# An adaLN block with a mixture of experts on one core: the shared network of six batches in tiles between the routed units

## The chip, the cores and the metric

The kernel runs on one core of a Trainium2 chip. The time is the device time of one execution in microseconds; it is the slowest core's, and there is only one. PE is the matmul engine, ACT the engine of activations, DVE and POOL are the two elementwise engines, and SP issues most transfers.

## The reference

x has 8 batches of 512 tokens with 128 channels. Modulation vectors come from a small product of a conditioning vector per batch. The block is attention (16 heads of 8 channels, binarized weights) and a feed-forward part, each with a layer norm that is modulated ahead and a gate behind:

```python
h = _layernorm(x) * (1 + ca) + sa
x = x + ga * attention(h)
h = _layernorm(x) * (1 + cb) + sb
x = x + gb * ffn(h)

def ffn(x):          # I = 256, E = 8 experts, the best 2 of each token
    shared = (silu(x @ shared_gate.T) * (x @ shared_up.T)) @ shared_down.T
    probs = sigmoid(x @ router_w.T + routing_bias)
    scores, indices = top_k(probs, 2); scores /= sum(scores)
    routed = sum over a token's 2 experts of score * expert(x)
    return shared + routed
```

An expert has the same form as the shared network, with weights of its own. Everything is in float32 outside of the attention's products.

## The kernel before, in words

The attention runs batch by batch and isn't touched. As each batch's second layer norm and router are done, POOL writes a record of each token (128 channels, score, home row) into a DRAM table sorted by expert: eight indirect DMAs of 128 rows a batch (scatter, `scatter_rows` at L733; two for each of a batch's four row tiles). DVE computes the rows ahead of that (`assign_rows`, with PE's `ranks`). The router and the ranks of the last batch, B_LAST, are done only while units are running already.

*Routed units.* The table is worked off in 43 units: 16 early pairs (256 rows each), which need only what was scattered ahead of the last batch, 12 late pairs, and 15 singles (128 rows). In step i of one loop PE does the up products of unit i (unit_up, L1764: four of 128 columns a row tile, in a pair four of 256), transposes the rows of unit i+2 (unit_T, L1752) and does the down products of unit i-2 (unit_dn, L1778). ACT does the silu (L966), copies the transposed rows (L961) and scales the result by the score (unit_y, L972). DVE copies the expert's weights (unit_weights, L1358), multiplies silu and up product (unit_act, L1344) and takes the home rows out of the records (unit_rows, L1339). SP loads the rows (load_unit, L622), and POOL sends the result to its home rows in DRAM by indirect DMA (send_unit, L794: two for a pair, one for a single). Rings are eight units deep.

*Around the last batch.* POOL does the scatter of batch 6, eight in a row, ahead of the last batch's rstd and modulation (modulate2, L719 and L724), and the scatter of batch 7, eight in a row, ahead of the send of unit 4. SP writes padding rows behind the end of each expert's region (pad_regions, L630), four at unit 13 and four at unit 14, and the late units' loads wait for it and for the scatters. DVE does the tables of the late units in five parts, late_tables, in steps 7 to 11.

*The shared network.* Its up products (shared_up, L1719, two halves j of a batch) have the silu on ACT (L948) and the product on DVE (shared_act, L1310) behind them, then the down products (shared_dn, L1729). Batches 0 to 2 go ahead of the units, with their gated sum into x1 on DVE (shared_sum, L1318 and L1321). Batches 3 to 7 follow the units: PE, ACT and DVE work on them while SP loads the two routed results of each batch (L652) in the order 3, 0, 4, 1, 5, 2, 6, 7. DVE finishes each batch (finish and finish_first): adds the two results (L1404), adds the shared network's down product (L1422, batches 3 to 7 only), multiplies by the gate (L1409) and adds to x1 (L1410); SP stores it (L655).

The order of every engine is written out by hand in its own block; waits are on semaphores that count.

## Time and profile before

| | us |
|---|---|
| median of 3 runs | 681.5 |
| lowest and highest | 673.94 and 687.77 |
| profiled execution | 677.96 |
| its span on the core | 676.2 |

Over the span PE is busy 615.7 us (91%), DVE 506.5 (75%), ACT 404.3 (60%), POOL 258.5 (38%). A time in the rows is the start in us from the span's beginning, then the busy time, the engine, the kernel's line, the operation, the tile written and the tiles read, and how often; in brackets stands the idle time ahead of it and what ended it. A line in a window gives its length and then for each engine the busy time and the number of records.

### The profile page before, as it was taken

How to read it: one execution, taken by the hardware profiler on the slowest of the kernel's cores; microseconds unless marked ns; L12 is line 12 of the kernel's file. 1: busy time of each engine (PE TensorE's matmuls, PEld its weight loads, DVE VectorE, ACT ScalarE, POOL GpSimd, SP SyncE). 2: the span in 40 equal slices, each digit the busy share in tenths (PEclk: the TensorE clock that was granted, in tenths of full speed). 3: DMA queues.
4: the chain of work that ended last, by engine and by line, in shares of the span. 5: the costliest groups of instructions: out<-in, count | busy, mean ns of one | idle time of the engine just before them, and what ended most of it. 6: DMA issues, size and time to landing. Idle time of an engine off the chain costs nothing.

```text
span 676.2 us, 10640 instructions
## 1 busy us (share of the span) xinstructions
PE 615.7 (91%) x3453; PEld 289.2 (43%) x3453; DVE 506.5 (75%) x1064; ACT 404.3 (60%) x790; POOL 258.5 (38%) x309
## 2 busy tenths in 40 slices
PE   5979999999999999999999999999999749886994
PEld 2332333333333333423333333232378638776863
DVE  5649888889989888888998888988376644333468
ACT  2136777687686777777778777678726224433520
POOL 4212022233462351444336234035245655565510
PEclk9669999999999999999999999999999959997998
DMA  3523132222332224222232122112612223221163
GB/s 102 150 54 98 52 90 89 66 72 66 93 93 65 80 71 130 76 84 78 74 94 75 64 68 90 41 37 77 187 35 57 67 75 102 70 60 56 51 240 135
DMA packets 49612, 56.87 MB, mean 84 GB/s; under 512 B 9833, under 2 KB 38795, under 8 KB 49556
## 3 DMA queue, kind: packets, MB, share of 16 engines
q1 hardware_dynamic: 43928, 46.26, 23.7%
q0 software_dynamic: 4320, 8.47, 3.7%
q10 hardware_dynamic: 1308, 1.46, 0.8%
q8 instruction: 28, 0.46, 0.3%
q14 instruction: 28, 0.23, 0.1%
HBM read 38.36 MB, written 17.92 MB: 83 GB/s over the span
## 4 chain that ended last, share of the span: by engine, by line
PE 67%; DVE 12%; ACT 6%; issue 5%; DMA 3%; SPq 3%; another core or an unknown queue 3%; POOL 1%; ACTq 0%; DVEq 0%; POOLq 0%
PE pv L1584 15%; PE st L1573 15%; PE mx L1558 14%; PE mx L1764 6%; DVE neg_max L1054 6%; PE st L1778 3%; PE misc L1451 3%; PE mx L1719 2%; PE misc L1478 2%; ACT pt L848 2%; PE st L1729 2%; PE misc L1484 1%; DMA even_qk<-k_parts 1%; DVE stats_sb L1003 1%
## 5 line engine op out<-in xcount | busy, mean ns | idle before, releaser
L848 ACT ACTIVATE pt<-st 128x512 f32<-128x512 f32 x496 | 282.2, 598 | 106.3 <-PE st L1573 97.5
L1054 DVE TENSOR_REDUCE neg_max<-mx 128x2 f32<-128x1024 f32 x248 | 294.3, 1215 | 51.7 <-PE mx L1558 48.4
L1584 PE MATMUL pv<-pt,vs 128*32 128x512 f32 x1024 | 136.4, 605 | 0.3 <-ACT pt L848 0.3
L733 POOL DMA_INDIRECT routed<-rec,row_u x64 | 63.8, 997 | 134.0 <-PE pv L1584 115.2
L1573 PE MATMUL st<-even_qk 74*128 74x512 bf16 x256 | 88.6, 387 | 5.0 <-DMA even_qk<-m_rows 2.7
L794 POOL DMA_INDIRECT results<-qs,home_u x71 | 71.7, 1010 | 52.2 <-ACT qs L972 27.4
L1573 PE MATMUL st<-qs,ks 74*128 74x512 bf16 x240 | 81.4, 383 | 1.8 <-ACT pt L848 1.1
L1558 PE MATMUL mx<-even_qk 72*128 72x512 bf16 x240 | 74.4, 392 | 6.5 <-DMA even_qk<-k_parts 3.1
L1558 PE MATMUL mx<-ks,qs 72*128 72x512 bf16 x256 | 76.5, 380 | 2.8 <-DVE neg_max L1054 2.5
L434 POOL TENSOR_TENSOR qk_r<-qk_f,qk_parts 128x512 f32<-128x512 f32 x15 | 17.4, 1163 | 110.0 <-DVE qk_parts L426 109.9
L1344 DVE TENSOR_TENSOR vs<-vs,mx 128x512 f32<-128x512 f32 (+1 forms) x29 | 17.2, 593 | 48.9 <-ACT vs L966 24.6
L1573 PEld LDWEIGHTS st<-even_qk 74*128 74x128 bf16 x256 | 20.7, 98 | 74.1 <-ACT pt L848 52.0
L1573 PEld LDWEIGHTS st<-qs,ks 74*128 74x128 bf16 x240 | 18.9, 98 | 67.5 <-ACT pt L848 51.6
L1764 PE MATMUL mx<-vs,pt 128*128 128x256 f32 (+1 forms) x224 | 45.9, 348 | 1.4 <-issue 0.9
L966 ACT ACTIVATE vs<-mx 128x512 f32<-128x512 f32 (+1 forms) x43 | 22.7, 527 | 40.4 <-PE mx L1764 29.0
L972 ACT ACTIVATE qs<-st,ks 128x128 f32<-128x128 f32 x71 | 23.2, 370 | 37.1 <-remote 22.7
L1584 PEld LDWEIGHTS pv<-pt,vs 128*32 128x32 f32 x1024 | 20.1, 108 | 52.9 <-issue 38.5
L1558 PEld LDWEIGHTS mx<-even_qk 72*128 72x128 bf16 x240 | 22.2, 100 | 38.3 <-DVE neg_max L1054 11.5
L1764 PEld LDWEIGHTS mx<-vs,pt 128*128 128x128 f32 x224 | 36.6, 196 | 4.3 <-issue 1.5
L1558 PEld LDWEIGHTS mx<-ks,qs 72*128 72x128 bf16 x256 | 23.8, 98 | 31.0 <-DVE neg_max L1054 7.8
L1752 PE MATMUL pv<-ident,ks 128*128 128x128 f32 x71 | 15.9, 288 | 23.0 <-ACT vs L961 16.1
L1764 PE MATMUL mx<-vs 128*128 128x256 f32 (+1 forms) x120 | 27.5, 379 | 0.0
(212 smaller groups left out, 784.5 us busy)
## 6 DMA issues: line engine op xcount, KB each, us to landing
even_qk<-q_parts SPq DMA_DIRECT2D x48, 96.0 KB
qs<-q_parts SPq DMA_DIRECT2D x48, 96.0 KB
ks<-k_parts SPq DMA_DIRECT2D x48, 96.0 KB
even_qk<-k_parts SPq DMA_DIRECT2D x42, 96.0 KB
ks<-routed SPq DMA_DIRECT2D x28, 130.0 KB
q_parts<-qk_parts SPq DMA_DIRECT2D x21, 128.0 KB
k_parts<-qk_parts SPq DMA_DIRECT2D x7, 384.0 KB, 2.4
x_in<-L_attn_x SPq DMA_DIRECT2D x8, 256.0 KB
```

The costliest lines, as they stand in the source:

```text
L733: pool.indirect_dma_start(out=routed_dram, out_offset=bass.IndirectOffsetOnAxis(ap=row_u[:, k, t:t + 1], axis=0), in_=rec[b.par][:, k, t, ...
L794: pool.indirect_dma_start(out=result_dram, out_offset=bass.IndirectOffsetOnAxis(ap=home_u[:, slot, h:h + 1], axis=0), in_=y_u[slot][:, h, ...
L848: act.activation(pt[n % 2][:, hh, :], score_bank(b, n, hh), ACT.Exp, scale=SCALE).then_inc(exp_done, 1)
L966: act.activation(silu_u[u % 2][:, 0:halves(u) * I], up_bank(u, 0), ACT.Silu).then_inc(silu_ready, 1)
L972: last = act.activation(y_u[u % RING][:, h, :], y_bank(u)[:, h, :], ACT.Copy, scale=xu[u % RING][:, h, C:C + 1])
L1054: dve.tensor_reduce(neg_max[g % 2][:, hh, 2 * half:2 * half + 2], mx_bank[half][:], AX_X, ALU.max, negate=True).then_inc(mx_free, 1)
L1451: last = pe.transpose(misc[:, t * P:(t + 1) * P], src(t), ident[:])
L1558: last = pe.matmul(mx_bank[half][:, t, :], qs[b.par][0:PROD, h, q0:q0 + P], ks[b.par][0:PROD, h, :], start=True, stop=True)
L1573: pe.matmul(score_bank(b, n, hh), ks[b.par][0:STACK, h, j * P:(j + 1) * P], qs[b.par][0:STACK, h, :], start=True, stop=True).then_inc(st_f ...
L1584: last = pe.matmul(pv_bank[32 * hh:32 * (hh + 1), :], vs[b.par][:, j, HG * g + hh, :], pt[n % 2][:, hh, :], start=(n % Y_SLOTS == 0), stop ...
L1764: last = pe.matmul(up_bank(u, m // IC)[:, m % IC * rows:(m % IC + 1) * rows], w_unit[u % WRING][:, m * P:(m + 1) * P], xuT[u % 2][:, 0:row ...
L1778: last = pe.matmul(y_bank(u)[:, h, :], act_u[u % ARING][:, first:first + P], w_unit[u % WRING][:, 2 * I + j * C:2 * I + (j + 1) * C], star ...
```

## The change: what it does

FIRST_SHARED goes from 3 to 2, so only batches 0 and 1 of the shared network are ahead of the units. Batches 2 to 7 are cut into 24 tiles of 128 tokens, one in each of the steps 3, 4, 6 to 15 and every second step from 16 to 38. In such a step PE does the tile's up products (tile_up, L1782 of the changed kernel) behind the unit's, and its down products (tile_dn, L1790) behind those of unit i-2; between the two ACT does tile_silu and DVE tile_act. All of a tile's products lie in the one bank misc. DVE gates the tile and adds it to x1 (tile_sum) at the start of the next step.

The scatter of batch 6 is spread: one of its records tiles behind each of the four silus of batches 0 and 1, one behind rstd, three behind modulate2. Its completion is waited for only ahead of the send of unit 1. The scatter of batch 7 goes in twos ahead of the sends of units 5 to 8. Padding is written two at a time at units 13 to 16. The ranks and rows of the last batch are done in step 5 (before: 6), late_tables in steps 6 to 10. In the tail, results come in the order of the batches; POOL adds the two results of batches 0 to 6 (sums_ready), and DVE multiplies by the gate and adds to x1; for batch 7 it does the sum too.

```diff
-FIRST_SHARED = 3
+FIRST_SHARED = 2
+TILE_STEPS = (3, 4) + tuple(range(6, EARLY_PAIRS)) + tuple(range(EARLY_PAIRS, UNITS))[0:24:2]
...
+        silu_t = [qk_f[i][:, 0:I] for i in range(2)]
+        act_t = [qk_f[i][:, I:2 * I] for i in range(2)]
+        gated_t = hT[:, 0:C]
...
-                if u == 13:
-                    pad_regions(range(0, E // 2))
-                if u == 14:
-                    pad_regions(range(E // 2, E))
+                if EARLY_PAIRS - 3 <= u <= EARLY_PAIRS:
+                    first = 2 * (u - EARLY_PAIRS + 3)
+                    pad_regions(range(first, first + 2))
...
-            for b in OUT_ORDER:
+            for b in range(B):
                 for k in range(K_TOP):
                     sp.dma_start(results[b][k], result_v[:, k, b]).then_inc(results_loaded[b], 16)
...
-            scatter(B_LAST.plus(-1))
+            for i in range(IC * FIRST_SHARED):
+                pool.wait_ge(s_silu, i + 1)
+                scatter(B_LAST.plus(-1), range(i, i + 1))
             rstd(mv2, ve2, var2_ready, rstd2, rstd2_ready, stats2_ready, B_LAST)
-            rows_scattered(B_LAST.plus(-1))
+            scatter(B_LAST.plus(-1), range(IC * FIRST_SHARED, IC * FIRST_SHARED + 1))
             modulate2(B_LAST)
+            scatter(B_LAST.plus(-1), range(IC * FIRST_SHARED + 1, K_TOP * TT))
...
             for u in range(UNITS):
-                if u == 4:
-                    scatter(B_LAST)
+                if u == 1:
+                    rows_scattered(B_LAST.plus(-1))
+                if 5 <= u < 5 + TT:
+                    scatter(B_LAST, range(K_TOP * (u - 5), K_TOP * (u - 4)))
                 send_unit(u)
+
+            for b in range(B - 1):
+                pool.wait_ge(results_loaded[b], 16 * K_TOP)
+                pool.tensor_tensor(results[b][0], results[b][0], results[b][1], ALU.add).then_inc(sums_ready, 1)
...
+            def tile_silu(q):
+
+                act.wait_ge(s_full, IC * FIRST_SHARED + q + 1)
+                act.activation(silu_t[q % 2], misc[:, 0:I], ACT.Silu).then_inc(s_silu, 1)
...
                 if i < UNITS:
                     unit_silu(i)
+                if i in TILE_STEPS:
+                    tile_silu(tile_at(i))
                 if i + 2 < UNITS:
                     unit_xT(i + 2)
...
+            def tile_act(q):
+
+                dve.wait_ge(s_silu, IC * FIRST_SHARED + q + 1)
+                dve.tensor_tensor(act_t[q % 2], silu_t[q % 2], misc[:, I:2 * I], ALU.mult).then_inc(s_act, 1)
+
+            def tile_sum(q):
+
+                done = FIRST_SHARED + q
+                row = tile_of(q)
+                dve.wait_ge(s_down, done + 1)
+                dve.wait_ge(s_out, done)
+                dve.tensor_tensor(gated_t, misc[:, 0:C], gb_bc[:, row // TT, :], ALU.mult).then_inc(s_gated, 1)
+                dve.wait_ge(s_gated, done + 1)
+                dve.tensor_tensor(x1[:, row, :], x1[:, row, :], gated_t, ALU.add).then_inc(s_out, 1)
...
-            shared_act(2, 1)
+            layer_norm2(B_LAST)
             shared_sum(1)
-            layer_norm2(B_LAST)
             for u in range(2):
                 unit_rows(u)
-            shared_sum(2)
             for i in range(UNITS):
                 ahead = i + 2
+                if i - 1 in TILE_STEPS:
+                    tile_sum(tile_at(i - 1))
...
                 unit_act(i)
+                if i in TILE_STEPS:
+                    tile_act(tile_at(i))
                 if ahead < UNITS:
                     unit_rows(ahead)
...
-                if i == 6:
+                if i == 5:
                     assign_rows(B_LAST, use(B_LAST, "rank_last"))
-                if i in (7, 8, 9, 10, 11):
-                    late_tables(i - 7)
+                if i in (6, 7, 8, 9, 10):
+                    late_tables(i - 6)
...
+            def tile_up(q):
+
+                if q == 0:
+                    pe.wait_ge(misc_free, use(B_LAST, "lg_last") + 1)
+                else:
+                    pe.wait_ge(s_gated, FIRST_SHARED + q)
+                if q == TILE_STEPS.index(6):
+                    pe.wait_ge(misc_free, use(B_LAST, "rank_last") + 1)
+                for m in range(2 * IC):
+                    last = pe.matmul(misc[:, m * P:(m + 1) * P], shared_w[:, m, :], h2T[:, tile_of(q) * P:(tile_of(q) + 1) * P],
+                                     start=True, stop=True)
+                last.then_inc(s_full, 1)
+
+            def tile_dn(q):
+
+                pe.wait_ge(s_act, IC * FIRST_SHARED + q + 1)
+                for j in range(IC):
+                    last = pe.matmul(misc[:, 0:C], act_t[q % 2][:, j * P:(j + 1) * P], shared_down[:, j, :],
+                                     start=(j == 0), stop=(j == IC - 1))
+                last.then_inc(s_down, 1)
...
-            shared_up(2, 0)
-            shared_up(2, 1)
+            unit_T(0)
             shared_dn(1)
-            unit_T(0)
-            shared_dn(2)
             unit_T(1)
...
-            shared_up(FIRST_SHARED, 1)
-            for j in range(IC):
-                shared_up(FIRST_SHARED + 1, j)
-            shared_dn(FIRST_SHARED)
-            for b in range(FIRST_SHARED + 2, B):
-                for j in range(IC):
-                    shared_up(b, j)
-                shared_dn(b - 1)
-            shared_dn(B - 1)
```

PE's order in steps 3 and 4, the first two with a tile, began like this before (mx are the units' up products, pv the transposes, st the units' down products; the router's row ends step 2):

```order
L1520 MATMUL misc<-router_T,h2T_now 128x8 x4
L1764 MATMUL mx1<-vs1,pt1 128x256 x4
L1752 MATMUL pv<-ident,ks1 128x128 x2
L1778 MATMUL st1<-vs1 128x128 x4
L1764 MATMUL mx0<-vs0,pt0 128x256 x4
L1752 MATMUL pv<-ident,ks1 128x128 x2
L1778 MATMUL st0<-pt1 128x128 x4
```

After the change the same two steps read as follows (the line numbers are those of the changed kernel):

```order
L1515 MATMUL misc<-router_T,h2T_now 128x8 x4
L1755 MATMUL mx1<-vs1,pt1 128x256 x4
L1782 MATMUL misc<-h2T,shared_w 128x128 x4
L1743 MATMUL pv<-ident,ks1 128x128 x2
L1769 MATMUL st1<-vs1 128x128 x4
L1790 MATMUL misc<-shared_down,qk_f0 128x128 x2
L1755 MATMUL mx0<-vs0,pt0 128x256 x4
L1782 MATMUL misc<-h2T,shared_w 128x128 x4
L1743 MATMUL pv<-ident,ks1 128x128 x2
L1769 MATMUL st0<-pt1 128x128 x4
L1790 MATMUL misc<-shared_down,qk_f1 128x128 x2
```

Each step has gained four up products and, behind the unit's down, two products that read the tile's act (in qk_f).

POOL's order from the scatter of batch 6 to its end was this (rec0 holds the records of batch 6, rec1 those of batch 7, results are the sends):

```order
L733 DMA routed<-rec0,row_u 33920x130 x8
L677 TENSOR_SCALAR ve2<-mv2 128x4
L679 TENSOR_TENSOR rstd2<-ve2,minus_half 128x4
L719 TENSOR_TENSOR ln2<-ln2,mod_now1 128x512
L724 TENSOR_TENSOR rec1<-ln2,mod_now1 128x4x128 x2
L726 COPY rec1<-home 128x8
L728 TENSOR_SCALAR home<-home 128x8
L794 DMA results<-qs1,home_u 8192x128 x8
L733 DMA routed<-rec1,row_u 33920x130 x8
L794 DMA results<-qs1,home_u 8192x128 x63
```

Now it is this, to the engine's end:

```order
L738 DMA routed<-rec0,row_u 33920x130 x4
L682 TENSOR_SCALAR ve2<-mv2 128x4
L684 TENSOR_TENSOR rstd2<-ve2,minus_half 128x4
L738 DMA routed<-rec0,row_u 33920x130
L724 TENSOR_TENSOR ln2<-ln2,mod_now1 128x512
L729 TENSOR_TENSOR rec1<-ln2,mod_now1 128x4x128 x2
L731 COPY rec1<-home 128x8
L733 TENSOR_SCALAR home<-home 128x8
L738 DMA routed<-rec0,row_u 33920x130 x3
L803 DMA results<-qs1,home_u 8192x128 x10
L738 DMA routed<-rec1,row_u 33920x130 x2
...
L803 DMA results<-qs1,home_u 8192x128 x55
L816 TENSOR_TENSOR qs1<-qs1 128x512 x4
L816 TENSOR_TENSOR ks1<-ks1 128x512 x3
```

Of batch 6's eight scatters four stand behind the last batch's rstd now, those of batch 7 come in twos between sends, and seven sums of 128x512 stand at the end.

## Rows read from the trace of the kernel before

**Rows 1.** Timeline of POOL, ACT and PE around the first unit, and PE's last down matmul.
```profile
484.41 1.08 POOL L733 DMA_INDIRECT routed<-rec,row_u  x1 [11.90 <-DVE row_u L1134]
...
495.92 1.33 ACT L948 ACTIVATE pt<-mx 128x512 f32<-128x512 f32 x2 [4.78 <-remote]
...
497.30 1.98 PE L1719 MATMUL mx<-h2T,shared_w 128*128 128x512 f32 x4 [0.67 <-DVE pt L1310]
...
503.13 1.89 PE L1764 MATMUL mx<-vs 128*128 128x256 f32 x8
...
641.65 0.61 PE L1778 MATMUL st<-vs 128*128 128x128 f32 x4
```

**Rows 2.** Timeline of PE, two pairs in a row.
```profile
561.12 1.89 PE L1764 MATMUL mx<-vs,pt 128*128 128x256 f32 x8
...
563.96 1.89 PE L1764 MATMUL mx<-vs,pt 128*128 128x256 f32 x8
```

**Rows 3.** Timeline of PE, a single and the next one's up.
```profile
628.58 1.06 PE L1764 MATMUL mx<-vs 128*128 128x128 f32 x8
629.48 0.27 PE L1752 MATMUL pv<-ident,ks 128*128 128x128 f32 x1
629.59 0.61 PE L1778 MATMUL st<-pt,vs 128*128 128x128 f32 x4
630.03 1.06 PE L1764 MATMUL mx<-vs 128*128 128x128 f32 x8
```

**Rows 4.** Windows: length, busy of PE, PEld, DVE, ACT, POOL, clock, DMA share, GB/s.
```profile
529.00:560.00 31.00, 17.10 (x83) 13.65 (x82) 15.22 (x58) 7.01 (x20) 19.41 (x20) 0.78 0.25 74
560.00:577.00 17.00, 17.00 (x108) 15.38 (x108) 6.75 (x16) 7.71 (x21) 11.19 (x12) 1.00 0.38 104
646.60:661.00 14.40, 14.40 (x70) 9.35 (x69) 11.80 (x19) 2.99 (x5) 0.00 (x0) 1.00 0.93 329
```

**Rows 5.** Timeline of POOL (first and last of fourteen) and SP at the padding.
```profile
527.88 0.96 POOL L733 DMA_INDIRECT routed<-rec,row_u  x1 [2.55 <-DVE row_u L1134]
...
544.75 0.97 POOL L794 DMA_INDIRECT results<-qs,home_u  x1 [0.30 <-issue]
...
529.88 11.54 SPq L630 DMA_DIRECT2D routed<-pad_row  x4
```

**Rows 6.** Timeline of POOL (first and last of six sends) and ACT, late pairs.
```profile
580.38 1.02 POOL L794 DMA_INDIRECT results<-qs,home_u  x1 [2.81 <-ACT qs L972]
...
586.80 1.01 POOL L794 DMA_INDIRECT results<-qs,home_u  x1 [0.30 <-issue]
...
589.11 0.63 ACT L972 ACTIVATE qs<-st,ks 128x128 f32<-128x128 f32 x2 [3.52 <-remote]
...
599.26 0.63 ACT L972 ACTIVATE qs<-st,ks 128x128 f32<-128x128 f32 x2 [3.46 <-remote]
```

**Rows 7.** Timeline of SP and DVE, first load of results to the last sum.
```profile
646.66 1.76 SPq L652 DMA_DIRECT2D qs<-results  x4
...
650.03 0.69 DVE L1404 TENSOR_TENSOR qs<-qs 128x512 f32<-128x512 f32 x1 [1.27 <-DMA qs<-results]
...
673.07 0.69 DVE L1410 TENSOR_TENSOR x<-x,ks 128x512 f32<-128x512 f32 x1
```

**Rows 8.** Timeline of ACT and DVE in the single of rows 3.
```profile
629.68 0.38 ACT L966 ACTIVATE vs<-mx 128x256 f32<-128x256 f32 x1 [0.52 <-issue]
...
630.09 0.42 DVE L1344 TENSOR_TENSOR vs<-vs,mx 128x256 f32<-128x256 f32 x1 [0.18 <-ACT vs L966]
```

**Rows 9.** Timeline of POOL and DVE side by side, and one late-table part.
```profile
503.63 1.27 POOL L719 TENSOR_TENSOR ln<-ln,mod_now 128x512 f32<-128x512 f32 x1 [5.67 <-DVE ln L1011]
...
504.32 1.12 DVE L1321 TENSOR_TENSOR x<-x,pt 128x512 f32<-128x512 f32 x1
...
528.43 0.38 DVE L1230 CAST end_row<-next_row 128x8 int32<-128x8 f32 x1
...
530.32 0.17 DVE L1163 CAST padded<-padded_i 128x8 f32<-128x8 int32 x1
```

97 lines of the change are left out of this document (29 added, 68 removed).

## The prediction

> **What bounds the kernel now.** I read the windows of busy time first, then the timelines of PE, ACT, POOL and DVE in the same stretches, and the waits last. The profiled execution took 677.96 us; its span is 676.2, so 1.76 lie around it. The median of the three runs is 681.5. The attention part runs to about 497 us and isn't touched. Three stretches remain.
>
> First the start of the routed units: PE works on the shared network of batch 2 from 497.30 and reaches the first unit at 503.13 [rows 1]. Ahead of that, at 495.92, stands a silu of ACT that was 4.78 us idle for something the profile calls remote, though its matmuls had been done; POOL had begun a run of eight scatters at 484.41, 1.27 apart.
>
> Second the units, 503.13 to the last down matmul at 641.65 [rows 1], 138.5 us. Where nothing holds it, PE spends 2.84 us on a pair (two starts of the up matmuls, 561.12 and 563.96 [rows 2]) and 1.45 on a single (628.58 to 630.03 [rows 3]). 28 pairs and 15 singles are 79.5 + 21.8 = 101.3; h2's transposes, router logits and ranks of the last batch I put at 1.7 more, an estimate: 103. The other 35.5 us are holds. Of them 529 to 560 has the most: 83 PE records at 18 a pair (8 for up, 2 transposes, 8 for down; 108 records in the 17.00 us after it are just six pairs) are 4.6 pairs or 13.1 us of 31.0, so 17.9 lost [rows 4]. There POOL ran fourteen indirect DMAs back to back, 527.88 to 544.75, and SP took 11.54 us over its first four padding writes [rows 5]. Of the other 17.6, 1.8 is an up product of batch 3 ahead of the last down (twice the columns of a single's 0.90). The rest comes in a rhythm: POOL sends six results in a row, 580.38 to 586.80, ACT's copy of y is then 3.52 us late, and the next one so late comes 10.15 us later [rows 6], after three pairs that need 8.5. So 1.7 us is lost in each such period. What I read from this: while POOL issues indirect DMAs without a gap, PE's completions reach the others late. The trace shows that only as coincidence.
>
> Third the tail: last down matmul to first load of results 5.0 us, and 29.5 from that load (646.66) to the end. DVE is busy until 673.76 there; it starts when the first results land at 650.03 and does acts of the shared network, sums, gates and residuals [rows 7]. The loads themselves are done by about 661: DMA is 93% busy up to there [rows 4].
>
> **The change part by part.**
>
> *Start.* Gone ahead of the first unit are shared_up(2) and shared_dn(2): what is left after 497.3 on PE is one down (16 records, four times a single's 0.44 [rows 3], 1.8) and two transposes with their copies, 0.4: the first unit at 499.5, 3.6 us earlier. The scatters now stand one behind each silu, four of the eight, and three more behind modulate2; no run of eight is left. If ACT's 4.78 goes with it, I estimate that about half of it, 2.3, shows on PE (other late work covers the rest), so the bounds are -3.6 and -5.9. Since no more than two scatters follow each other there, I stand near the second: **-5.0**.
>
> *Tiles between the units.* A tile is four 128-column up products and two down ones. A single's up is the same four: 628.58 to 629.48, 0.90; a single's down is the same two: 629.59 to 630.03, 0.44 [rows 3]. So a tile costs PE 1.34 us, and 24 of them **+32.2**. PE had no idle time in steps without a hold, so nothing hides this.
>
> *The wait inside a step.* tile_dn waits for tile_silu (ACT) and tile_act (DVE) of its own step. In the trace up ends at 629.64, silu runs 0.38 from 629.68, act 0.42 from 630.09 to 630.51 [rows 8]: with 0.1 back to PE about 1.0 us. Queued behind it on PE is the next unit_up, so all units wait. In a single PE has one transpose and a down between, 0.11 + 0.44 [rows 3], so about 0.5 shows, and 0.6 where ACT's copy of a transpose stands ahead. In a pair it has twice that, 1.1: hidden. Six of the 24 tiles lie in singles: **+3.6**; ends 0 and 24 x 1.0. tile_up waits for the previous tile's gate product, which DVE does at the start of the step while PE does the unit's up: hidden, unless DVE is late.
>
> *DVE's tables beside tiles.* The last batch's five parts of late tables (about 2.1 us each, 528.43 to 530.49 [rows 9]) now meet steps with tiles. DVE needs 6.75 us for six pairs in 560 to 577 (108 PE records), 1.13 each [rows 4]; a tile adds act 0.42 and two small products that I put at 0.25 each, between a cast and that act. 1.13 + 0.92 + 2.1 = 4.1 against a step of 2.84 + 1.34 = 4.18. It just fits, so only the order costs (tile_sum stands behind the tables): 0.3 a step, **+1.5**; ends 0 and 5 x 2.1.
>
> *Scatter of batch 7 and padding.* Eight scatters in one block become two ahead of each send of units 5 to 8; eight padding writes in two steps become two in each of four. The 17.9 us goes as a block. But two scatters and two sends are 4 x 1.27 = 5.1 us in a step of 4.18, so POOL falls behind by 0.9 in each of four steps, and runs of some six remain there. I give each the price of a run of six, 1.7: **6.8** remain.
>
> *The other holds.* POOL's sends were 2 x 1.27 = 2.54 in a pair's 2.84, 89%: once it was late it stayed late and sent in bursts. With a tile it is 2.54 in 4.18, 61%; in singles with every second step tiled, 2.54 in 4.24. A backlog now empties within two steps. I take these holds as gone; the ends for all holds together are 1 and 29 (below).
>
> Unit stage: 103 + 32.2 + 3.6 + 1.5 + 6.8 = 147.1 against 138.5, **+8.6**.
>
> *Between units and loads.* 5.0 us today, in which two shared_up of batch 3 stood ahead of the last down matmul's send. PE is free now: **-0.8**, an estimate between 0 and -1.3: y's copy, a send and the load's issue in a row, with nothing of the shared network between.
>
> *Tail.* PE's work for five batches, DVE's ten acts and five adds of the down product are gone; the sum of the two results goes to POOL for seven batches. A loads' bound: 14.4 us to the landing of the last results (646.6 to 661.0 [rows 4]), three DVE operations of batch 7 at 0.72 (2.2), and 2.4 from DVE's last end to the end of the span [rows 7]: 19.0. The other end is POOL and DVE taking turns: 3.4 to the first landing, seven times 1.27 + 0.69 + 0.69 = 18.6, 2.2 and 2.4: 26.6. In the trace, POOL's 128x512 product took 1.27 us, and a DVE addition of that size that lay across it 1.12 where the same size takes 0.69 [rows 7, 9]: slowed, not stopped for its whole length. By that a batch costs DVE 0.72 + 1.12 and a gap, 1.88: 3.4 + 1.3 + 7 x 1.88 + 2.2 + 2.4 = 22.4. I take it: **-7.1** against 29.5 (ends -10.5 and -2.9).
>
> A rule bears on this: the Trainium skill, page "SBUF — State Buffer", section "Who interferes with whom", says that a DVE instruction with two SBUF inputs contends with a GpSimd instruction that reads SBUF, and that the shared port is held for a whole instruction while the other blocks. By this rule the tail would be 26.6. The trace's 1.12 is 0.43 above 0.69, between no contention and a full block of 1.27; the fourth rival below is that case.
>
> Sum: -5.0 + 8.6 - 0.8 - 7.1 = -4.3, so 677.96 - 4.3 = **673.7 us**, 1.1% under the median. About 2% (667.9 to 695.1) is what a measurement of this kernel can tell from no change.
>
> **The rivals.**
> 1. Every hold goes. POOL is at 61%, no long run is left, and holds shrink to 1 us; ACT's early wait goes whole (-5.9) and the tail is landing-bound (19.0). Units 103 + 32.2 + 3.6 + 1.5 + 1 = 141.3, +2.8; sum -5.9 + 2.8 - 0.8 - 10.5 = -14.4: 663.6. For it: in 560 to 577 PE is busy 17.00 of 17.00 with sends going on [rows 4]. Against: the four steps with scatters overload POOL by the sum above.
> 2. Slower: the rhythm of holds stays, and each now hits the wait inside the step. A hold makes ACT 3.5 us late [rows 6]; PE could cover half of it, but stands at tile_dn with only 1.1 us of work, so 2.4 show in steps with a tile (24 of 43) and 1.7 elsewhere: 2.1 on average. 14 periods of three units: 29.3. Units 169.6, +31.1; sum +18.2: 696.2. It becomes slower than 2% from holds of 28.2 us, and slower than before from 11.1. For it: the rhythm shows where neither scatters nor padding ran [rows 6]. Against: POOL's share falls.
> 3. The padding doesn't come free by being spread: the slow SP (2.9 us a write) rather than POOL's run sets when the late units load, and PE waits 17.9 there as before. Units 103 + 37.3 + 17.9 = 158.2, +19.7; sum +6.8: 684.8. Against: those writes lay beside POOL's run of fourteen [rows 5], and that run is broken up.
> 4. POOL and DVE take turns in the tail, 26.6: 677.9.
>
> **How the numbers follow.** Forecast 0.40, with its own range 668 to 682 (holds 2 to 14, tail 21 to 24). Rival 1 0.25, rival 2 0.12, rival 3 0.10, rival 4 0.13. Faster by over 2%: most of rival 1 and the low edge of the forecast, 0.28. Slower by over 2%: rival 2 and the far side of rival 3, 0.14. Within: 0.58. The range that leaves two in ten out goes from rival 1's, 662, to between rivals 3 and 2, 692.
>
> **What would show it.** First unit's up 5 us earlier and no ACT idle of 4 us before it; a step of a tiled pair 4.2 us from up to up, of a tiled single 3.3 to 3.4; no PE gap of 9 us near the padding, and gaps of 1 to 2 us in the four steps with scatters; POOL's sends in twos with gaps; in the tail DVE waiting for POOL's sums, and 22 us from first load to end. Tiled pair steps of 5 us or over, or ACT waits of 3 us recurring every third unit, would make it wrong on the slow side; a stage of units under 142 us on the other.

## The result

The changed kernel takes 692.16 us at the median of 10 runs, the kernel before 679.94 at the median of 10: a ratio of 1.0175, 95% interval 1.0127 to 1.0223. The ratio leaves out executions that came out more than 1.5% above the fastest of their kernel. The changed kernel is slower; whether by more than 2% the interval doesn't settle. Forecast were 673.7 us and a range of 662 to 692; the time came out on the other side of the kernel before, and outside the range by 0.2 us. The profiled execution took 688.66 us with a span of 686.9, 10.7 more than before.

The windows of the changed kernel, from the first unit's up to the last down, from there to the first load of results, and to the end (columns as in [rows 4]):

```profile
497.90:656.40 158.50, 142.19 (x996) 132.13 (x997) 92.08 (x276) 66.85 (x182) 85.55 (x85) 0.97 0.21 59
656.40:662.10 5.70, 0.68 (x4) 0.49 (x4) 0.00 (x0) 0.73 (x2) 3.30 (x4) 0.94 0.02 0
662.10:686.90 24.80, 0.00 (x0) 0.00 (x0) 16.18 (x17) 0.00 (x0) 11.06 (x7) 0.50 0.72 254
```

The units take 158.5 us where they took 138.5; the way to the first load 5.7 (5.0); the tail 24.8 (29.5). In the middle stretch PE is busy for 142 of 158.5 us, so 16 us of it are idle. The timeline at the stretch's ends, with PE's first shared_up ahead of it:

```profile
484.17 1.98 PE L1712 MATMUL mx<-h2T,shared_w 128*128 128x512 f32 x4
...
493.39 0.60 ACT L961 ACTIVATE pt<-mx 128x512 f32<-128x512 f32 x1 [2.01 <-PE mx L1712]
...
497.89 1.97 PE L1755 MATMUL mx<-vs 128*128 128x256 f32 x8 [0.53 <-ACT vs L977]
...
656.40 0.68 PE L1769 MATMUL st<-vs 128*128 128x128 f32 x4
```

The silu ahead of the first unit waits for its own matmuls again, 2 us and not 4.78 [rows 1], and the first unit's up comes at 497.89, 5.2 us earlier than before. The last down starts at 656.40, 14.8 us later. In the kernel before PE's first shared_up stood here:

```profile
483.93 1.98 PE L1719 MATMUL mx<-h2T,shared_w 128*128 128x512 f32 x4
```

Counted from there, the first unit comes after 13.7 us instead of 19.2.

A pair with a tile, from one up to the next, on PE (L1782 is tile_up, L1743 the transposes, L1769 the unit's down, L1790 tile_dn):

```profile
568.58 1.89 PE L1755 MATMUL mx<-vs,pt 128*128 128x256 f32 x8
570.31 1.05 PE L1782 MATMUL misc<-h2T,shared_w 128*128 128x128 f32 x8
571.20 0.38 PE L1743 MATMUL pv<-ident,ks 128*128 128x128 f32 x2
571.42 1.06 PE L1769 MATMUL st<-vs 128*128 128x128 f32 x8
572.32 0.69 PE L1790 MATMUL misc<-shared_down,qk_f 128*128 128x128 f32 x4
572.84 1.89 PE L1755 MATMUL mx<-vs,pt 128*128 128x256 f32 x8
```

There is no gap: tile_dn finds its input ready. The step takes 4.26 us against 2.84 [rows 2], so a tile costs 1.42. A single with a tile:

```profile
641.81 1.06 PE L1755 MATMUL mx<-vs 128*128 128x128 f32 x8
642.71 1.06 PE L1782 MATMUL misc<-h2T,shared_w 128*128 128x128 f32 x8
643.60 0.27 PE L1743 MATMUL pv<-ident,ks 128*128 128x128 f32 x1
643.71 0.61 PE L1769 MATMUL st<-pt,vs 128*128 128x128 f32 x4
644.69 0.71 PE L1790 MATMUL misc<-shared_down,qk_f 128*128 128x128 f32 x4 [0.37 <-DVE qk_f L1344]
645.24 1.06 PE L1755 MATMUL mx<-vs 128*128 128x128 f32 x8
```

Here PE stands 0.37 us at tile_dn and the step takes 3.43 against 1.45 [rows 3], 1.98 more. Three places stand out beside these two patterns. The first is step 4: ACT, DVE and PE, with the last batch's router between the units.

```profile
513.11 1.28 ACT L883 ACT_TABLE_LOAD   x1
514.41 0.23 ACT L883 ACTIVATE probs<-logits 128x32 f32<-128x32 f32 x1
514.65 1.28 ACT L982 ACT_TABLE_LOAD   x1
515.95 0.60 ACT L982 ACTIVATE vs<-mx 128x512 f32<-128x512 f32 x1
...
516.45 0.29 DVE L1352 TENSOR_TENSOR hT<-misc,gb_bc 128x128 f32<-128x128 f32 x1
...
516.79 1.16 PE L1782 MATMUL misc<-h2T,shared_w 128*128 128x128 f32 x8 [2.12 <-DVE hT L1352]
```

The router's logits need another table on ACT, and silu needs its own back (1.28 us each). DVE's choice of experts waits for the first of these loads (probs, at 514.41), and behind it in DVE's queue stands tile_sum of the tile before (516.45), for which tile_up waits 2.12 us with the whole of PE's queue behind it. The step took 7.73 us. The granted clock from 514 to 521 was 0.79 on the mean, and products behind the wait ran longer: the unit's down took 1.86 instead of 1.06. The second is the last batch's scatters, with POOL's first and last DMA of a run and then ACT, DVE and PE:

```profile
536.69 1.00 POOL L803 DMA_INDIRECT results<-qs,home_u  x1 [2.43 <-ACT qs L988]
...
545.69 0.96 POOL L738 DMA_INDIRECT routed<-rec,row_u  x1 [0.30 <-issue]
...
543.90 0.60 ACT L982 ACTIVATE vs<-mx 128x512 f32<-128x512 f32 x1 [5.31 <-remote]
548.23 0.38 ACT L973 ACTIVATE qk_f<-misc 128x256 f32<-128x256 f32 x1 [3.73 <-remote]
...
548.65 0.42 DVE L1344 TENSOR_TENSOR qk_f<-qk_f,misc 128x256 f32<-128x256 f32 x1 [3.43 <-ACT qk_f L973]
...
549.12 1.23 PE L1790 MATMUL misc<-shared_down,qk_f 128*128 128x128 f32 x4 [6.94 <-DVE qk_f L1344]
550.14 2.91 PE L1755 MATMUL mx<-vs,pt 128*128 128x256 f32 x8
```

POOL issues eight indirect DMAs back to back. ACT's silu of the unit, whose matmuls ended at 540.2, comes at 543.90; the tile's silu, with matmuls ended at 541.1, at 548.23; DVE begins at 548.65, as that silu ends, and PE at 549.12, as DVE ends. PE lost 6.94 us there, and the up behind it took 2.91 us instead of 1.89. The third is step 1: POOL's modulation of the last batch beside DVE's copy of weights, which takes 1.64 where it takes 0.55 by itself, and PE's up of unit 2 that waits for DVE. The kernel before had a copy as slow in that place, and the act of unit 0 behind it:

```profile
505.37 1.62 DVE L1358 COPY pt<-even_qk 128x768 f32 x1
506.91 0.68 DVE L1344 TENSOR_TENSOR vs<-vs,mx 128x512 f32<-128x512 f32 x1
```

In the changed kernel that act begins at 503.90, 3.0 us earlier, while PE's first unit is 5.2 earlier; the rest is PE's wait. Its rows:

```profile
500.73 2.83 POOL L729 TENSOR_TENSOR rec<-ln,mod_now 128x512 f32<-128x512 f32 x2
...
502.34 1.64 DVE L1381 COPY pt<-even_qk 128x768 f32 x1
503.90 0.67 DVE L1367 TENSOR_TENSOR vs<-vs,mx 128x512 f32<-128x512 f32 x1
...
504.72 1.96 PE L1755 MATMUL mx<-vs,pt 128*128 128x256 f32 x8 [1.61 <-DVE vs L1367]
```

The tail, with SP's first load, POOL's sums, and DVE's products and sums that lie beside them:

```profile
662.09 3.66 SPq L657 DMA_DIRECT2D qs<-results  x8
...
668.05 4.83 POOL L816 TENSOR_TENSOR qs<-qs 128x512 f32<-128x512 f32 x3 [1.26 <-DMA qs<-results]
...
671.68 1.74 DVE L1434 TENSOR_TENSOR qs<-qs,gb_bc 128x512 f32<-128x512 f32 x1
673.45 1.64 DVE L1435 TENSOR_TENSOR x<-x,qs 128x512 f32<-128x512 f32 x1
...
683.77 0.69 DVE L1435 TENSOR_TENSOR x<-x,ks 128x512 f32<-128x512 f32 x1
```

POOL needs 1.6 us for a sum (1.27 alone, [rows 9]), and DVE 1.63 to 1.75 for an operation that takes 0.69 [rows 7]. DVE ends at 684.46.

The next table has PE's time from one up to the next for steps 0 to 15, worked out from the starts in the timelines. A step without a tile takes 2.84, one with a tile 4.26, undisturbed.

```
step           0     1     2     3     4     5     6     7     8     9    10    11    12    13    14    15
before      1.94  2.67  3.72  2.92  2.84  3.03  3.04  2.92  2.84  3.41  4.26 14.85  5.71  3.85  2.84  2.84
after       2.03  4.80  3.72  4.34  7.73  3.45  4.44  4.26  5.63 11.85  5.28  4.64  4.26  4.26  4.26  4.26
e1 sums     2.02  4.80  3.73  4.34  7.66  3.50  4.44  4.26 10.09  5.58  4.26  7.03  4.26  4.26  4.26  4.26
e7 sends    2.02  4.80  5.41  4.34  8.18  2.97  4.53  4.26  9.74  4.26  9.81  6.57  4.26  4.26  4.26  4.26
e2 singly   2.02  4.81  3.73  4.34  7.93  3.22  4.56  8.96  6.35  4.26  4.27  6.36  4.26  6.02  4.26  4.27
e9 block    2.02  4.79  5.33  4.35  6.62  2.97  4.44 10.45  6.92  6.31  5.95  4.68  4.27  4.26  4.26  4.26
e13 gap .65 2.02  4.80  3.73  4.34  7.99  3.17  4.44  4.26  7.86  4.26  6.15  5.09  6.38  5.82  4.27  4.25
e14 gap 1.1 2.02  4.79  5.40  4.34  6.63  2.97  4.43  4.26  5.64  4.26  5.90  4.83  4.26  5.10  6.30  4.26
e3 router   2.02  4.81  3.73  2.92  2.84  4.22  5.33  4.25  9.29  6.48  4.26  7.21  4.26  4.27  4.26  4.26
```

Around the scatters the changed kernel lost 1.37 + 7.59 + 1.02 + 0.38 = 10.4 us (steps 8 to 11); the kernel before 17.9 (steps 9 to 13). How far such a loss varies by itself can be read from e1, e4, e7 and e8, whose edits lie behind these steps: 9.9, 9.9, 13.3 and 10.0 us. So a difference of 3 us here, from one trace each, shows nothing.

### The profile page after: what moved, and what is told of

It is laid out like the page before. It is cut to its first block, busy times and chain, and to the rows that moved or that the text cites. A ratio compares the mean times of both kernels' runs of the same rounds, so it can differ in the third digit from the quotient of the medians.

```text
span 686.9 us, 10985 instructions
## 1 busy us (share of the span) xinstructions
PE 613.9 (89%) x3597; PEld 300.9 (44%) x3597; DVE 519.3 (76%) x1110; ACT 408.0 (59%) x802; POOL 271.0 (39%) x316
## 4 chain that ended last, share of the span: by engine, by line
PE 66%; DVE 16%; ACT 5%; DMA 4%; issue 4%; another core or an unknown queue 1%; SPq 1%; POOL 1%; DVEq 1%; ACTq 0%; POOLq 0%
PE pv L1579 15%; PE st L1568 14%; PE mx L1553 13%; PE mx L1755 6%; DVE neg_max L1065 6%; PE st L1769 4%; PE misc L1446 2%; PE misc L1473 2%; PE misc L1782 2%; ACT pt L863 2%; PE misc L1790 2%; PE misc L1479 1%; DVE x L1435 1%; DMA even_qk<-k_parts 1%
## 5 line engine op out<-in xcount | busy, mean ns | idle before, releaser
L803 POOL DMA_INDIRECT results<-qs,home_u x71 | 73.2, 1032 | 68.9 <-ACT qs L988 51.3
L982 ACT ACTIVATE vs<-mx 128x512 f32<-128x512 f32 (+1 forms) x43 | 22.5, 523 | 62.4 <-PE mx L1755 52.9
L1367 DVE TENSOR_TENSOR vs<-vs,mx 128x512 f32<-128x512 f32 (+1 forms) x29 | 17.2, 592 | 22.0 <-ACT vs L982 14.9
L1782 PE MATMUL misc<-h2T,shared_w 128*128 128x128 f32 x192 | 25.6, 276 | 3.3 <-DVE hT L1352 3.2
L1782 PEld LDWEIGHTS misc<-h2T,shared_w 128*128 128x128 f32 x192 | 24.5, 192 | 5.3 <-DVE hT L1352 4.5
```

The lines of the kernel that those rows point to most:

```text
L803: pool.indirect_dma_start(out=result_dram, out_offset=bass.IndirectOffsetOnAxis(ap=home_u[:, slot, h:h + 1], axis=0), in_=y_u[slot][:, h, ...
L982: act.activation(silu_u[u % 2][:, 0:halves(u) * I], up_bank(u, 0), ACT.Silu).then_inc(silu_ready, 1)
L1782: last = pe.matmul(misc[:, m * P:(m + 1) * P], shared_w[:, m, :], h2T[:, tile_of(q) * P:(tile_of(q) + 1) * P], start=True, stop=True)
```

## The experiments

Each is compared with the changed kernel or the kernel before, as its expectation says. The median of the kernel before lay between 674.9 and 679.9 us from one series to the next, so medians of different series can't be set against each other to a few us. By ratio to the kernel before in their own series, e1 to e4 lie at 1.019 to 1.023, and the changed kernel at 1.0175: none of the four is measurably faster as a whole. What a mend is worth is read from its stage in one trace. First four that each mend or undo one thing in the changed kernel.

**e1: the tail's sums on DVE.**

```diff
-            for b in range(B - 1):
-                pool.wait_ge(results_loaded[b], 16 * K_TOP)
-                pool.tensor_tensor(results[b][0], results[b][0], results[b][1], ALU.add).then_inc(sums_ready, 1)
...
-                if b < B - 1:
-                    dve.wait_ge(sums_ready, b + 1)
-                else:
-                    dve.wait_ge(results_loaded[b], 16 * K_TOP)
-                    linked(dve.tensor_tensor(r, r, results[b][1], ALU.add))
+                dve.wait_ge(results_loaded[b], 16 * K_TOP)
+                linked(dve.tensor_tensor(r, r, results[b][1], ALU.add))
```

> The changed kernel, but in the tail DVE adds the two results of every batch itself, and POOL does none of the seven sums. Theory (POOL and DVE take turns in the tail: in the changed kernel a DVE operation that meets a POOL sum takes 1.63 to 1.75 us instead of 0.69, and a sum 1.6): DVE then needs 24 operations of 0.72 or less, 17.2 us, after the first results; first load to end 3.4 + 17.2 + 2.4 = 23.0 us against 24.8, so 1.8 us faster than the changed kernel. Rival (POOL's sums do take work off DVE, and the tail is bound by something else): DVE has 7 x 0.7 = 4.9 us more to do, 29.7 us, 4.9 slower.

Median 689.63 us. DVE's timeline, first batch and last operation:

```profile
666.12 0.69 DVE L1426 TENSOR_TENSOR qs<-qs 128x512 f32<-128x512 f32 x1 [8.95 <-DMA qs<-results]
...
682.45 0.69 DVE L1428 TENSOR_TENSOR x<-x,ks 128x512 f32<-128x512 f32 x1
```

First load at 662.80, end at 685.6: 22.8 us against 24.8. With seven operations more DVE ended earlier, as each takes 0.69 again. POOL's help cost 2 us: in the nine traces with its sums (the changed kernel, e2 to e4, e7 to e9, e13, e14) the tail took 24.6 to 25.4, in the two without (here and e10) 22.8 and 22.5.

**e2: the scatters one by one.** Two ahead of the send of unit 4, one ahead of each of units 5 to 10.

```diff
-                if 5 <= u < 5 + TT:
-                    scatter(B_LAST, range(K_TOP * (u - 5), K_TOP * (u - 4)))
+                if u == 4:
+                    scatter(B_LAST, range(0, 2))
+                if 5 <= u < 11:
+                    scatter(B_LAST, range(u - 3, u - 2))
```

> The changed kernel, but the last batch's eight scatters stand as two ahead of the send of unit 4 and one ahead of each of units 5 to 10, instead of two ahead of each of units 5 to 8. Theory (a run of POOL's indirect DMAs without a gap, of four or more, makes PE's completions late): no step has more than three to four in a row, so the waits of 1.1 and 6.9 us at PE near 535 and 549 go, with the slow clock behind the second: 8 to 9 us faster than the changed kernel. Rival A (the wait at 549 comes from SP's padding writes or the late tables, which are still there): it stays, within 2 us of the changed kernel. Rival B (the later end of the scatters delays the loads of the late units): a new PE wait for a load of rows at unit 16, as long as the one removed.

Median 690.3 us; 10.7 us lost in steps 7, 8, 11 and 13 (table): the loss began a step earlier, as the scatters do, and stayed. This is rival A's figure, but not its reason, since padding and tables stood where they were. My theory isn't tested by it: with the sends between them POOL still issued seven indirect DMAs without a gap (525.07 to 534.03), where I had meant no more than four. Rival B failed; no load of late rows was waited for.

**e3: no tiles in steps 3 and 4.** Two tiles go to steps 40 and 42 instead. Step 42's sum isn't added in this kernel, so one tile's DVE work of 0.6 us is left out.

```diff
-TILE_STEPS = (3, 4) + tuple(range(6, EARLY_PAIRS)) + tuple(range(EARLY_PAIRS, UNITS))[0:24:2]
+TILE_STEPS = tuple(range(6, EARLY_PAIRS)) + tuple(range(EARLY_PAIRS, UNITS))[0:28:2]
```

> The changed kernel, but no tiles in steps 3 and 4; two more stand at the end, in steps 40 and 42. Theory (tile 4 waits for a sum on DVE that stands behind the last batch's choice of experts, and that behind two table loads on ACT): PE's wait of 2.1 us at 516.8 goes, and 1.5 to 2 us of slow clock behind it; the two tiles cost 0.6 each more in singles, and may delay the last sends: 2 to 3 us faster than the changed kernel. Rival (the same chain holds the units themselves): the wait moves to the unit's down or up matmul of step 4 or 5, and the time is the same or 1 us longer.

Median 687.68 us. Steps 3 to 5 took 9.98 us instead of 15.52: 5.5 less, of which 2.8 is the two tiles' own work. So the meeting of tile and router costs 2.7, as the theory had it; a wait of 0.9 for DVE's marks remains in front of the ranks, and step 6 takes 0.9 more than in the changed kernel, which leaves 1.8.

**e4: in singles the tile's down one step later.**

```diff
-                if i in TILE_STEPS:
+                if i in TILE_STEPS and i < PAIRS:
                     tile_dn(tile_at(i))
+                if i - 1 in TILE_STEPS and i - 1 >= PAIRS:
+                    tile_dn(tile_at(i - 1))
...
-                if i - 1 in TILE_STEPS:
+                if i - 1 in TILE_STEPS and i - 1 < PAIRS:
                     tile_sum(tile_at(i - 1))
+                if i - 2 in TILE_STEPS and i - 2 >= PAIRS:
+                    tile_sum(tile_at(i - 2))
```

> The changed kernel, but in the singles (steps 28 to 38) a tile's down products stand one step later, and its sum on DVE too. Theory (in a single the trip from PE over ACT and DVE back to PE is not covered): the six waits of 0.4 to 0.8 us at tile_dn go, a tiled and an untiled single take 4.2 to 4.3 us together instead of 4.88, 3 to 3.5 us faster than the changed kernel. Rival (POOL's sends or ACT set the pace there, 2 x 1.29 us and 2.2 us for two singles): the waits move to the up or down matmul of the next unit, less than 1 us faster.

Median 688.7 us. PE, a tiled single and the next:

```profile
636.67 1.06 PE L1757 MATMUL mx<-vs,pt 128*128 128x128 f32 x8
...
639.01 1.06 PE L1757 MATMUL mx<-vs,pt 128*128 128x128 f32 x8
...
640.46 0.61 PE L1792 MATMUL misc<-shared_down,qk_f 128*128 128x128 f32 x4
640.91 1.06 PE L1757 MATMUL mx<-vs 128*128 128x128 f32 x8
```

No wait at tile_dn (640.46); the two steps took 4.24 us together, against 4.88. Where holds didn't intervene the theory's figure is right. But a wait of 2.67 us in front of a tile_up stands at 631.59, and steps 28 to 41 together took 34.4 us against 34.8: of the 3 to 3.5 us expected 0.4 came, the rival's figure.

Next, parts of the change alone, put into the kernel before.

**e5: spread scatters, spread padding, tables a step earlier, without tiles.** The edits are those lines of the change's diff.

> The kernel before with one part of the change alone: the last batch's scatters in twos ahead of the sends of units 5 to 8, padding two at a time at units 13 to 16, ranks and tables one step earlier. No tiles, tail and start as before. Theory (spreading moves the hold and shrinks it a little; what is gained stays below the loss by tiles): the stretch around the scatters loses 10 to 15 us instead of 17.9, so 3 to 8 us faster than the kernel before. Rival (without tiles POOL has 89% to do, so the spread scatters make a longer row of runs): the same as before or up to 4 us slower.

Median 675.95, a ratio of 0.9985 to before (0.9954 to 1.0016): no change that can be measured, the rival's figure. Steps 9 to 13 lost 13.7 us against 17.9, as the theory had it, but the whole did not follow. From first to last up the units took 131.6 us in the profile, 135.0 before. Against this, the changed kernel's 156.5 make the 24 tiles worth 24.9 us of the units' time, 1.04 each, less than the 1.42 to 1.98 that each takes in its step. The holds of the later units pay for the difference: in steps 16 to 41 e5 loses some 16 us to them, the changed kernel 2.3.

**e6: spread scatters of batch 6 alone.**

> The kernel before with another part alone: batch 6's scatters are spread as in the change (four behind silus, one behind rstd, three behind modulate2; completion waited for ahead of the send of unit 1). Three batches of the shared network stay ahead of the units. Theory (ACT's wait of 4.78 us ahead of the first unit comes from the run of eight): the wait goes, the first unit starts 1.5 to 2.5 us earlier, and the whole is as much faster. Rival (that wait is hidden behind PE's own work on batch 2, and the start's gain of 5.2 in the changed kernel is batch 2's absence alone): no change, first unit within 0.5 us of 503.1.

Median 676.27, ratio 1.0009 (0.9971 to 1.0048). ACT's wait went, but the first unit stood at 503.70, since PE had batch 2 to do anyway. The attention ahead ends up to 5 us earlier or later from trace to trace, so the start is better counted from PE's first shared_up: 19.2 us to the first unit in the kernel before, 18.4 here (485.27 to 503.70), 15.9 in e11 (486.47 to 502.32), which lacks batch 2 without this part, and 13.7 in every run with both. So the spread alone brings 0.8 us, batch 2's absence alone 3.3, and the spread another 2.1 once batch 2 is gone. The rival is right that PE's work hides the wait here, and wrong that the gain is batch 2's absence alone.

Then what a run of POOL's indirect DMAs does by itself. For units 16 to 27 of the changed kernel, sends are held back and issued together.

```diff
+            def together(u):
+                return 16 + (u - 16) // 2 * 2 + 1 if 16 <= u < 28 else u
...
-                hold(pool, yu_ready, u + 1)
+                hold(pool, yu_ready, together(u) + 1)
```

**e7: four in a row.**

> The changed kernel, but for units 16 to 27 POOL sends two units' results together (it waits for the second of them, then issues four indirect DMAs in a row). Where units 16 to 27 ran, the changed kernel has no hold at all. Theory (a hold needs a run of POOL's indirect DMAs without a gap, of more than three): holds appear in that stretch, with ACT idle for something remote, some 1 us in each of the six groups: 4 to 8 us slower than the changed kernel. Rival (holds come from scatters, padding or the unit's place, not from runs of sends): the stretch stays at 4.26 and 2.84 us a step.

Median 697.42 us. In POOL's timeline a group of four stands as meant (first and last):

```profile
596.30 0.98 POOL L807 DMA_INDIRECT results<-qs,home_u  x1 [4.83 <-ACT qs L992]
...
600.16 1.05 POOL L807 DMA_INDIRECT results<-qs,home_u  x1 [0.30 <-issue]
```

Yet all steps of that stretch took 2.84 or 4.26: four sends in a row hold nothing. The units took 10.1 us more, mostly elsewhere: 6.3 in steps 32 to 34, where the late sends made a run of eight (627.65 to 638.19) and step 32 took 7.60 instead of 3.4, and 4.6 in step 2 and at the scatters, ahead of anything that the edit touches.

**e8: six in a row** (3 in place of 2 in the lines above).

> As the run with sends by two, but three units and six indirect DMAs in a row. Theory: four groups, each with a hold of 1.7 to 3 us as behind the runs of six in the kernel before: 7 to 12 us slower than the changed kernel, more in a group than with four in a row. Rival (run length doesn't matter): steps of 4.26 and 2.84 us throughout.

Median 702.65 us. Three steps of the stretch were longer, by 0.5, 1.8 and 1.2 us, less than expected; the fourth group made a run of eight (631.11 to 641.40), with a step of 9.78. Of sends alone, then, four in a row cost nothing, six a little and eight much.

**e9: the scatters in one block**, as before, in the changed kernel.

> The changed kernel with one part undone: the last batch's eight scatters stand in one block ahead of the send of unit 4, as before. Padding stays in twos. Theory (the loss at the scatters is set by how many indirect DMAs POOL has to issue there, 8 + 2 a step, not by their pattern): PE loses 9 to 12 us around steps 7 to 11 as with twos (10.4) and with the single ones (10.7); within 3 us of the changed kernel. Rival (the spreading does shorten it): 15 us or more lost there, 5 us or more slower than the changed kernel.

Median 691.78 us; 13.0 us lost in steps 7 to 11 (table), 2.6 more than with twos, between the theory's 9 to 12 and the rival's 15. It lies within the 9.9 to 13.3 that the twos lost in five traces, so what the spreading is worth isn't shown; it isn't the reason for the slowdown.

**e13 and e14: gaps between sends and scatters.** As the pattern made no difference that shows and four sends were free, what was left of the theory was the gap. POOL clears an unused tile ahead of and behind each pair of scatters: its gap grows from 0.30 to 0.65 us with one clear and to 1.06 with two (shown here; e13 has `range(1)`).

```diff
+            def pause():
+                for _ in range(2):
+                    pool.memset(spare[:, spares[0], :], 0.0)
+                    spares[0] += 1
...
                 if 5 <= u < 5 + TT:
+                    pause()
                     scatter(B_LAST, range(K_TOP * (u - 5), K_TOP * (u - 4)))
+                    pause()
```

> The changed kernel, but POOL clears a small unused tile (128x440 bf16) ahead of each of the last batch's four pairs of scatters and behind it, so that no more than two of its indirect DMAs follow each other without other work between. Theory (runs of DMAs without a gap make PE's completions late): the loss in steps 8 to 11 falls from 10.4 to 6 us or less, though POOL has more to do. Rival (the loss comes from how much POOL has to issue there, or from the DMAs themselves): 9 us or more, plus what the clearing takes.

> As the run with the small gap, with two such clears at each place. Theory: the loss falls further, to 4 us or less. Rival: 10 us or more, larger than with the small gap.

POOL's timeline with the large gap:

```profile
533.13 0.96 POOL L740 DMA_INDIRECT routed<-rec,row_u  x1 [0.30 <-issue]
534.08 0.88 POOL L803 MEMSET spare<- 128x440 bf16 x2
535.14 1.11 POOL L811 DMA_INDIRECT results<-qs,home_u  x1 [0.17 <-issue]
```

With the small gap steps 8 to 13 still lost 10.0 us (692.18 at the median). With the large one steps 8 to 11 lost 3.6 us, and 2.9 more came in steps 13 and 14, where POOL sends what it has put off; 685.26 at the median, and no wait of ACT for something remote in this stretch. Together these 6.5 us still lie below the 9.9 to 13.3, and POOL did the same DMAs and more besides, so neither their number nor the padding makes the loss by itself; it followed how POOL's DMAs were spaced. How much is won is less clear: the units took 154.8 us against 156.5, and the ratio to the kernel before, 1.0108 (1.0049 to 1.0167), overlaps the changed kernel's.

Nor is it shown that a gap of this length is enough. In e1, as in e4, e7 and e8, POOL itself paused for 0.95 us or a little more between two runs of four, and ACT's silu still came late:

```profile
533.08 1.89 PE L1748 MATMUL mx<-vs,pt 128*128 128x256 f32 x8
...
533.72 0.96 POOL L738 DMA_INDIRECT routed<-rec,row_u  x1 [0.30 <-issue]
535.63 0.99 POOL L803 DMA_INDIRECT results<-qs,home_u  x1 [0.95 <-issue]
...
539.49 0.95 POOL L738 DMA_INDIRECT routed<-rec,row_u  x1 [0.30 <-issue]
...
539.25 0.60 ACT L978 ACTIVATE vs<-mx 128x512 f32<-128x512 f32 x1 [4.49 <-remote]
```

The unit's up ended at 534.97, within the pause; the silu began at 539.25, and step 8 took 10.09 us. Fours with a pause lost as much as eight without one; only the run with pairs and 1.06 us lost less.

Last, versions that put pieces together.

**e10: three mends.** DVE does the sums; tiles in steps 6 to 18 and every second one to 40; up at a step's end, down behind the next unit's up.

> The changed kernel with three mends: DVE does all sums of the tail, no tiles in steps 3 to 5 (they stand in steps 6 to 18 and in every second step up to 40), and a tile's up products stand at the end of a step and its down products behind the up products of the next unit, so that the trip over ACT and DVE is covered by at least 0.9 us of PE's work in singles and 1.7 in pairs. Theory (the parts add up): 1.3 for the sums, 2 to 3 for the router, 3 to 4 for the singles, 6 to 8 us faster than the changed kernel, still 2 to 5 us slower than the kernel before. Rival (a hold at the scatters swallows what is gained ahead of it): 2 to 4 us.

Median 689.55 us, ratio 1.0182 (1.0104 to 1.0261); the span of 685.7 is 1.2 less than the changed kernel's, no difference that can be told. The tail gave its 2 us, but steps 7 to 11 lost about 12 us, and a tiled pair's step took 4.50 where 13 tiles follow each other. The rival's figure is the nearer one. Its reason isn't shown, as the 12 us are no more than the changed kernel's own order lost in some traces.

**e11: four tiles** for batch 2 in the singles of the kernel before, at steps 28, 31, 34 and 37, in the form of e10; five batches stay in the tail.

> The kernel before with batch 2 alone taken out of the start and put as four tiles into steps 28, 31, 34 and 37, in the form of the mended kernel (up at a step's end, down behind the next up). Batches 3 to 7 stay in the tail, DVE does all sums, scatters and padding as before. Theory (in the kernel before POOL sets the pace of the singles: 1.27 us of 1.45, and 12 us are lost in holds there, so PE has room for four tiles of 1.42 that cost nothing, while the start gains the 4.8 us that batch 2 took): 4 to 7 us faster than the kernel before. Rival (holds do not shrink where PE has more to do): the start's gain and the tiles' 5.7 cancel, the same as before.

Median 680.57, ratio 1.0028 (0.9989 to 1.0067). The units took 139.5 us from first to last up against 135.0, more than the start's 3.3 (from the first shared_up). The rival's figure holds.

**e12: four tiles, with the start and the spread scatters of the change,** and batch 1's sum behind unit 0's act:

```diff
-            shared_sum(1)
...
                 unit_act(i)
+                if i == 0:
+                    shared_sum(1)
```

> The run with four tiles, together with those parts of the change that don't depend on the other twenty: batch 6's scatters behind the silus, the last batch's scatters and the padding in twos, ranks and tables a step earlier; and batch 1's gated sum on DVE stands behind the first unit's act instead of ahead of it. Theory (the start's gain needs both batch 2's absence and the spread scatters: each alone brought 0.8 us, together 5.2; and 2 us of it are given back where DVE's sum of batch 1 holds up the first units' weights): first unit 5 us earlier than in the kernel before, step 1 below 3 us, four tiles cost 2 to 3; 3 to 6 us faster than the kernel before. Rival (what is gained ahead of a hold at the scatters is lost in it): within 2 us of the kernel before.

Median 677.25, ratio 1.0031 (1.0004 to 1.0058). The first unit came at 497.98, 13.7 us after the first shared_up as in the changed kernel, and step 1 took 3.07 instead of 4.8, but steps 8 to 13 lost 14.9 us and a step of singles took 9.97. The rival's figure holds; that the hold at the scatters took the gain is not shown, since the kernel before lost 17.9 there.

**e15 and e16: the large gaps** in e5's kernel and in e12's.

> The kernel before with the last batch's scatters and padding in twos (as in the run of that part alone, 673.0 us of span) and the large gaps around the scatters. Theory (same cause as in the changed kernel): the 14 us lost in steps 10 to 15 fall to 5 or less there; POOL is 0.8 us later at each of eight places, so some of it comes back as a longer rhythm of holds behind: 3 to 8 us faster than the kernel before. Rival (POOL is the bound without tiles, and a gap is as long as the hold it avoids): within 2 us of the kernel before.

> The run with the parts put together (four tiles, start, 675.1 us of span) and the large gaps around the scatters. Theory: it lost 16 us between steps 8 and 13 and falls by 6 to 10 us: 5 to 9 us faster than the kernel before. Rival: within 2 us of the kernel before.

Ratios 1.0039 (1.0007 to 1.0070) and 1.0038 (1.0007 to 1.0069). In e15 e5's step of 12.93 us is gone, the longest of the pairs is 6.45, but steps 9 to 17 are all a little longer and lose 16.0 us together, 15.0 in e5. In e16 steps 8 to 13 lose 7.2 instead of e12's 14.9, and steps 14 and 15 lose 7.7 instead of nothing. The gaps put off the last scatter, and with it SP's loads of the late units: in step 14 PE waits for the first late rows, 2.89 us in e15 and 4.75 in e16. That is the wait that rival B of e2 had in mind. Both rivals' figures hold; no version beat the kernel before.

## Why the prediction was wrong

The step that failed is the unit stage, forecast at +8.6 us and measured at +20.0, which is 11.4 of the 15.1 us missed. Of these, 7.9 are terms that the sum had at 0: a tile that meets the router in step 4, DVE beside POOL in step 1, and holds left in the singles. Another 2.1 are the scatters and 1.6 the tiles, both priced too low. The tail (2.4) and the way to the first load (1.5) make most of the rest.

Against the sum of the prediction (in us; after minus before; the 35.5 are taken over from it and not measured again):

```
term                       predicted  measured
start of the first unit        -5.0      -5.2
units                          +8.6     +20.0
  24 tiles, with waits        +35.8     +37.4
  scatters, tables (left)       8.3      10.4
  step 4, tile and router         0       3.5
  step 1, POOL beside DVE         0       2.1
  holds in singles (left)         0       2.3
  holds of before             -35.5     -35.5
  rest                            0      -0.2
last down to first load        -0.8      +0.7
tail                           -7.1      -4.7
sum                            -4.3     +10.8
```

- *Start.* Right, in its parts too: batch 2's absence alone 3.3 us (forecast 3.6) and ACT's wait 2.1 (2.3), as e11 and e6 show from the first shared_up.
- *Tiles.* The step 1.34 was 0.08 too small: in a pair the next up begins 0.52 us after tile_dn, and not 0.44. The singles' wait of 0.6 is confirmed (1.98 - 1.42 = 0.56; e4 takes it away).
- *The cover of a tile by the unit's work* is the step that failed most plainly. The prediction named DVE's tables as what could make tile_sum late and passed over the last batch's router, whose work on ACT and DVE lies in steps 3 and 4, with two table loads in ACT's queue. Before, PE's down products were two steps behind the up products and it didn't notice (step 4: 2.84). A tile has no such lead: 3.5 us, of which e3 gave back 2.7 in steps 3 to 5 and lost 0.9 in step 6.
- *Scatters.* That POOL's DMAs make PE's completions late is supported by e14, where spacing them left 6.5 of the 10.4 us; e1's pause of 0.95 us, which took nothing away, leaves open what it takes. The price of a run of six for each of the four steps was wrong: one run of eight cost 7.6 us, since ACT waited twice in it, once for the unit and once for the tile, and PE could not go past tile_dn. That is rival 2's mechanism at one place. Rival 3 is out: SP wrote its padding in pairs of 1.5 to 2.84 us, and PE waited for no late row.
- *The other holds.* Right: from step 12 to 26 not one step is disturbed. In singles a hold of 2.3 stayed.
- *Step 1.* DVE's sum of batch 1, which before was done ahead of the first unit, now lies behind it and beside POOL's modulation, where batch 2's sum had been. PE comes 5.2 us earlier and DVE only 3.0; 2.1 us went there. e12, which moves that sum, took 1.7 of it away.
- *Last down to first load.* The singles without tiles at the end again fill POOL, which the estimate had left out: four sends from 653.0 at 1.34 to 1.47 us each, the last y at 658.09, the last send 659.87. +0.7 and not -0.8.
- *Tail.* I took the value in which DVE alone is slowed, 1.12 beside POOL. The trace shows 1.63 to 1.75 for DVE and 1.6 for POOL: both are slowed, as rival 4 had it, but they don't take turns in full. Five DVE operations from 670.12 to 678.35 make 1.65 for one with the sum beside it, and not 1.27 + 0.69 = 1.96. So 24.8 lies between the 22.4 taken and rival 4's 26.6. The Trainium skill (page "SBUF — State Buffer", section "Who interferes with whom") has a DVE instruction with two SBUF inputs contend with a GpSimd instruction that reads SBUF. The trace agrees that they contend, by the 1.63 to 1.75 above; the 1.65 for both is less than the 1.96 of full turns.

Rival 2 had given 696 for holds at each tile; the changed kernel has that hold once, in step 9. No rival held the many small misses that came out at 1.5 to 3.5 us each: step 4, step 1, singles, last sends and tail make 11.8 of the 15.1 us missed.

What stays open is why PE's completions come late while POOL issues, and what run and what gap it takes. Sends alone cost nothing four in a row (e7), a little six in a row (e8) and much eight in a row (e7, e8). With scatters between, eight cost much, with gaps of 0.30, of 0.65 (e13) and of 0.95 us after four (e1) alike, and less only as pairs with 1.06 us between (e14). It shows at what follows PE: inside the run above ACT's silu ended at 544.50 and DVE's product on it began at 544.53. DVE to PE was quick as well (549.07 to 549.12), but that was behind the run.

## What to carry to other kernels

Work that is put between other work must have the lead that the other work has: a product that goes from PE over two engines and back in one step makes PE wait for whatever stands in those engines' queues, there even for a table load. Before a part goes to another engine in a tail, price it with both engines running: here 1.27 and 0.69 became 1.6 and 1.7, and doing all on one engine was 2 us faster. And a gain in one stage is not yet a gain of the whole: three versions with an earlier start or cheaper tiles (e10, e12, e16) ended within 1.6 us of the span they started from. In e16 one can see where a gain went: what the gaps took off steps 8 to 13 came back as a wait for the late rows.
